# Reordering the last attention body, the key projection's banks and the experts' last row tiles

### What does this kernel compute?

```python
# attention part, per batch
h = einsum('ct,cd->dt', x, wcond[subject])          # conditioned input
xk, xv, xr, xg = (h + (shift(h) - h) * maa for maa in (k, v, r, g))
r, k, v, g = xr @ Wr.T, xk @ Wk.T, xv @ Wv.T, gelu(xg @ Wg.T)
y = chunked_decayed_attention(r, k, v)              # 16 heads, a state carried over chunks
x1 = x + (groupnorm(y) * ln_w + ln_b) * g @ Wo.T
# expert part, all 4096 rows
du = zX * lap_x(x1) + zY * lap_y(x1) + zR * x1 * (1 - x1)
gate, e = max, argmax of softmax(du @ Wr + br)      # one of 8 experts
pos = running count of the rows of e                # rows beyond CAP = 512 are dropped
out = x1 + gate * (relu(gate * du @ W1[e] + b1) @ W2[e] + b2)
```

### What was edited?

In the last bodies the transposes of batch 6 get four banks of their own and are issued together, then its logits, then Wo; the prefix of batch 6 follows Wo. The transposed values go to another tile. The router of batch 6 is split around residual and laplacian, and its scatter follows the vertical sums. The splits of the first expert weights move to other places. In every body the key projection takes banks 2, 3, 0, 1 for its first tile, the keys are evacuated ahead of the scaling of mixed tiles 10 and 11, and the last z_lo stands ahead of the third laplacian. In the experts the second half of the down product goes row tile by row tile, and each row tile gets bias and gate one right after the other.

```diff
         def dut_of(b, k):
-            return xw_flat[:, k * D:(k + 1) * D] if is_last(b) else dut[:, k % 2, :]
+            return kr[:, 1, k, :] if is_last(b) or is_before_last(b) else dut[:, k % 2, :]
         def transpose_bank(b, k):
-            return LOW[k] if is_last(b) else LOW[2 + k % 2] if is_before_last(b) else HIGH[k % 2]
+            if is_before_last(b):
+                return (LOW[2], LOW[3], HIGH[0], HIGH[1])[k]
+            return LOW[k] if is_last(b) else HIGH[k % 2]
         def logit_bank(b):
-            return HIGH[0] if is_last(b) else HIGH[3] if is_before_last(b) else HIGH[2]
+            return HIGH[0] if is_last(b) else LOW[0] if is_before_last(b) else HIGH[2]
         def prefix_bank(b):
-            return HIGH[1] if is_last(b) else LOW[3] if is_before_last(b) else LOW[1]
+            return HIGH[1] if is_last(b) else HIGH[3] if is_before_last(b) else LOW[1]
...
# PE, project
-                    for m in range(KT):
+                    order = (2, 3, 0, 1) if p == PK_ and tt == 0 else range(KT)
+                    for n, m in enumerate(order):
...
# PE, the body after batch 7
                     variance(b - 1, KT - 1)
-                    du_transpose(b - 2, 0)
-                    du_transpose(b - 2, 1)
-                    logits(b - 2, 0)
-                    du_transpose(b - 2, 2)
-                    logits(b - 2, 1)
-                    du_transpose(b - 2, 3)
-                    logits(b - 2, 2)
-                    logits(b - 2, 3)
-                    prefix(b - 2)
+                    for k in range(KT):
+                        du_transpose(b - 2, k)
+                    for k in range(KT):
+                        logits(b - 2, k)
                 if (b - 1).exists():
                     output_product(b - 1)
                 if is_last(b - 1):
+                    prefix(b - 2)
                     du_transpose_last(b - 1)
...
# PE, e_down
+                steps = [(0, r) for r in range(KT)] + [(1, r) for r in range(KT)]
+                if part == 1:
+                    steps = [(m, r) for r in range(KT) for m in (2, 3)]
...
# ACT, body
                     z_high(b - 1, 1)
-                    z_high(b - 1, 2)
                 if is_last(b - 1):
                     du_evac(b - 2)
+                if before:
+                    z_high(b - 1, 2)
                 if now:
+                    proj_evac(b, PK_, LOW)
                     h_scaled(b, 10)
                     h_scaled(b, 11)
-                    proj_evac(b, PK_, LOW)
...
# DVE, body
-                if is_last(b - 1):
-                    dve.wait_ge(s_pv, 16 * B)
-                    w_low(Step(0, 0), 0, 0)
                 if before:
                     z_low(b - 1, 1)
                     normalize(b - 1, KT - 1)
-                if is_last(b - 1):
-                    router(b - 2, 0)
...
+                if before:
+                    z_low(b - 1, 3)
                 if lap:
                     laplacian(b - 2, 2)
-                if before:
-                    z_low(b - 1, 3)
...
                 if is_last(b - 1):
-                    router(b - 2, 1)
+                    router(b - 2, 0)
+                    dve.wait_ge(s_scat, 64 * (B - 2) + N_ZERO)
                     for n in range(KT):
                         residual(b - 1, (n,))
                         laplacian_row(b - 1, n)
                     for n in range(KT):
                         laplacian_sum(b - 1, n)
+                    router(b - 2, 1)
                 if is_last(b - 2):
+                    dve.wait_ge(s_pv, 16 * B)
+                    w_low(Step(0, 0), 0, 0)
+                    router(b - 2, 0)
+                    router(b - 2, 1)
+                    dve.wait_ge(s_scat, 64 * B + N_ZERO)
                     w_low(Step(0, 0), 0, 1)
                     w_low(Step(0, 0), 1, 0)
-                    router(b - 2, 0)
-                    router(b - 2, 1)
...
# DVE, results
                 for r in range(KT):
                     dve.wait_ge(s_down, t.at(8, 4 * e + r + 1))
                     dve.tensor_tensor(res[:, e, r, :], HIGH[r][:], b2_sb[:, e, :], ALU.add).then_inc(s_b2, 1)
-                for r in range(KT):
                     dve.wait_ge(s_b2, t.at(8, 4 * e + r + 1))
                     dve.tensor_scalar(res[:, e, r, :], res[:, e, r, :], gate_e[:, e, r:r + 1], None,
...
# POOL, body
                 if is_last(b - 1):
-                    scatter(b - 2)
                     for n in range(KT):
                         vertical(b - 1, n)
+                    scatter(b - 2)
```

More of the change, by code:

```diff
@@ L513, in project @@
                             ins.then_inc(s_proj, 1)
-                        elif m == KT - 1:
+                        elif n == KT - 1:
                             ins.then_inc(s_used, 1)
@@ L527, in output_product @@
                         pe.wait_ge(s_mask, b.at(16, 16))
-                        if r == KT - 1:
-                            pe.wait_ge(s_rt, (b - 1).at(NR, RT_BANK))
                     for k in range(KT):
@@ L539, in du_transpose @@
                     pe.wait_ge(s_lap, b.at(20, 20))
-                if k >= 2:
-                    pe.wait_ge(s_dev, b.at(4, k - 1))
-                elif is_before_last(b):
+                if is_before_last(b):
                     if k == 0:
                         pe.wait_ge(s_st, (b + 1).at(5, 5))
-                    else:
-                        pe.wait_ge(s_pev, (b + 1).at(16, 16))
+                    elif k == 1:
+                        pe.wait_ge(s_pev, (b + 1).at(16, 16))
+                    else:
+                        pe.wait_ge(s_mask, (b + 1).at(16, 16))
+                elif k >= 2:
+                    pe.wait_ge(s_dev, b.at(4, k - 1))
                 else:
@@ L560, in du_transpose_last @@
                             pe.wait_ge(s_sd, b.at(4, 4))
-                        if n == 0 and k == 2:
-                            pe.wait_ge(s_dev, (b - 1).at(4, 4))
-                            pe.wait_ge(s_rt, (b - 1).at(NR, RT_PREFIX))
+                            pe.wait_ge(s_rt, (b - 1).at(NR, RT_BANK))
                         last = pe.transpose(transpose_bank(b, k)[:, r * P:(r + 1) * P], du[:, r, k * P:(k + 1) * P], ident)
@@ L571, in logits @@
                     if is_before_last(b):
-                        pe.wait_ge(s_mask, (b + 1).at(16, 16))
+                        pe.wait_ge(s_sd, (b + 1).at(4, 3))
                     elif not is_last(b):
@@ L587, in prefix @@
                     pe.wait_ge(s_pev, (b + 2).at(16, 4 * PG_ + 2))
+                elif is_before_last(b):
+                    pe.wait_ge(s_x1, (b + 1).at(4, 1))
                 pe.matmul(prefix_bank(b)[:, 0:E], tri, cnt[:], start=True, stop=False, skip_group_check=True)
@@ L810, in e_down @@
                     pe.wait_ge(s_wlo, t.at(4, 2 * e + 2))
-                for m in (2 * part, 2 * part + 1):
-                    pe.wait_ge(s_hlo, t.at(8, 4 * e + m + 1))
-                    for r in range(KT):
+                steps = [(0, r) for r in range(KT)] + [(1, r) for r in range(KT)]
+                if part == 1:
+                    steps = [(m, r) for r in range(KT) for m in (2, 3)]
+                for m, r in steps:
+                        if r == 0:
+                            pe.wait_ge(s_hlo, t.at(8, 4 * e + m + 1))
                         if m == 0 and not first:
@@ L959, in du_evac @@
                     if is_last(b):
-                        if k == 0:
-                            act.wait_ge(s_scat, 64 * (B - 1) + N_ZERO)
+                        act.wait_ge(s_log, (b - 1).at(4, k + 1))
+                    elif is_before_last(b):
+                        act.wait_ge(s_pv, 16 * B)
                     elif k >= 2:
@@ L1041, in body @@
                 if is_last(b - 1):
+                    lap_factor(b - 1, 0)
                     router_exp(b - 2)
-                    for n in range(KT):
+                    for n in range(1, KT):
                         lap_factor(b - 1, n)
                     top_edge(b - 1)
+                    w_high(Step(0, 0), 1, 0)
+                    w_high(Step(0, 0), 1, 1)
                 if is_last(b - 2):
@@ L1070, in body @@
                         lap_factor(b - 1, c)
-                        if c >= 2:
-                            w_high(Step(0, 0), c - 2, 0)
-                            w_high(Step(0, 0), c - 2, 1)
+                        if c == 2:
+                            w_high(Step(0, 0), 0, 0)
+                            w_high(Step(0, 0), 0, 1)
                     if c == KT - 1:
```

### What did one profiled run look like?

The page is one execution under the profiler, slowest core; times in us unless marked ns, Lnnn a source line. Parts: engine busy times, 40 slices in busy tenths (PEclk is TensorE's granted clock), DMA queues, the critical chain, the costliest instruction groups (busy, mean ns, idle before and its releaser), DMA issues.

```text
span 1075.5 us, 18234 instructions
## 1 busy us (share of the span) xinstructions
PE 973.8 (91%) x7232; PEld 734.7 (68%) x7232; DVE 717.5 (67%) x1441; ACT 500.7 (47%) x807; POOL 144.8 (13%) x106
## 2 busy tenths in 40 slices
PE   6889999999999999999999999999766399999992
PEld 2665786678677767767776776677545288888881
DVE  2775753793888488577938875794897446565541
ACT  3753752663475347337623843573361044444520
POOL 0003010000200010020001001100304103353522
PEclk9899999999999999999999999999787589999997
DMA  7008304002301410230042014002512254757643
GB/s 260 32 32 336 145 1 139 1 1 99 119 1 40 138 41 1 79 138 2 1 125 92 1 40 144 35 1 98 197 41 98 84 210 89 245 136 247 113 52 39
DMA packets 38978, 99.32 MB, mean 92 GB/s; under 512 B 5890, under 2 KB 6146, under 8 KB 34802
## 3 DMA queue, kind: packets, MB, share of 16 engines
q1 hardware_dynamic: 30034, 70.82, 19.1%
q0 software_dynamic: 8864, 27.40, 10.3%
HBM read 58.23 MB, written 35.78 MB: 87 GB/s over the span
## 4 chain that ended last, share of the span: by engine, by line
PE 63%; DVE 18%; ACT 8%; issue 4%; DMA 4%; SPq 1%; POOL 1%; ACTq 0%; DVEq 0%; POOLq 0%
PE bank L485 14%; PE bank L487 13%; PE bank L486 13%; PE bank L494 8%; PE bank L578 3%; DMA xw<-in_wcond 3%; PE bank L669 2%; PE bank L610 2%; ACT mix_hi L889 2%; DVE mixed_even L1175 2%; PE bank L655 2%; DVE zt L1377 2%; DVE mix_lo L1181 2%; ACT mixed_even L879 2%; PE bank L792 1%
## 5 line engine op out<-in xcount | busy, mean ns | idle before, releaser
L485 PE MATMUL bank<-mix_hi,p_hi 128*128 128x512 f32 x384 | 156.9, 408 | 12.6 <-DVE mix_lo L1181 8.3
L487 PE MATMUL bank<-mix_hi,p_lo 128*128 128x512 f32 x384 | 150.6, 392 | 0.0
L486 PE MATMUL bank<-mix_lo,p_hi 128*128 128x512 f32 x384 | 150.4, 392 | 0.0
L494 PE MATMUL bank<-xw 128*128 128x512 f32 x224 | 104.8, 605 | 3.0 <-DMA xw<-in_wcond 3.0
L1600 POOL TENSOR_TENSOR rdec<-kr,rpow 128x512 f32<-128x512 f32 x24 | 31.3, 1329 | 559.0 <-PE bank L578 473.1
L1331 DVE TENSOR_TENSOR att<-bank,decay 128x512 f32<-128x512 f32 x128 | 81.3, 681 | 22.2 <-PE bank L610 18.0
L485 PEld LDWEIGHTS bank<-mix_hi,p_hi 128*128 128x128 f32 x384 | 72.6, 189 | 34.3 <-DVE mix_lo L1181 13.4
L1650 POOL DMA_INDIRECT out_rows<-res,tok_i x32 | 68.3, 2134 | 142.3 <-DVE res L1548 135.0
L487 PEld LDWEIGHTS bank<-mix_hi,p_lo 128*128 128x128 f32 x384 | 72.4, 189 | 15.8
L486 PEld LDWEIGHTS bank<-mix_lo,p_hi 128*128 128x128 f32 x384 | 72.8, 190 | 12.6
L494 PEld LDWEIGHTS bank<-xw 128*128 128x128 f32 x224 | 39.8, 190 | 49.8 <-issue 41.0
(11 more groups left out here) (183 smaller groups left out, 2176.7 us busy)
## 6 DMA issues: line engine op xcount, KB each, us to landing
w_raw<-in_w SPq DMA_DIRECT2D x16, 1024.0 KB, 10.7
slots<-du POOLq DMA_DIRECT2D x8, 1032.0 KB
rows_sb<-slots SPq DMA_DIRECT2D x8, 1032.0 KB, 4.7
xw<-in_x SPq DMA_DIRECT2D x32, 256.0 KB, 3.0
xw<-in_wcond SPq DMA_DIRECT2D x32, 256.0 KB, 3.6
x1h<-in_x SPq DMA_DIRECT2D x8, 1024.0 KB, 4.9
out_rows<-x1h SPq DMA_DIRECT2D x8, 1024.0 KB
x1h<-x1h SPq DMA_DIRECT2D x16, 224.0 KB
```

Of the source, the lines that this page charges most:

```text
L485: pe.matmul(dst, lhs_hi, rhs_hi, start=start, stop=False)
L486: pe.matmul(dst, lhs_hi, rhs_lo, start=False, stop=False)
L487: return pe.matmul(dst, lhs_lo, rhs_hi, start=False, stop=stop)
L494: last = pe.matmul(dst[:], xw[:, 0, r, m * P:(m + 1) * P], xw[:, 1, r, :], start=r == 0, stop=r == KT - 1)
```

### What were the times without the change?

| what | before |
|---|---|
| median of 3 runs | 1081.4 us (1077.97 to 1082.67) |
| profiled execution, its own time | 1077.34 us |
| its span | 1075.5 us |
| PE busy | 973.8 us (91%) |
| DVE busy | 717.5 us (67%) |
| ACT busy | 500.7 us (47%) |
| POOL busy | 144.8 us (13%) |
| mean granted TensorE clock | 0.958 |
| granted clock, 796 to 814 us | 0.65 |
| granted clock, 814 to 819 us | 0.56 |
| granted clock, 819 to 828 us | 1.00 |

### Did it help?

| what | before | after |
|---|---|---|
| median | 1080.65 us (1077.97 to 1082.67, 4 runs) | 1065.17 us (1062.5 to 1065.87, 4 runs) |
| profiled execution, its own time | 1077.34 us | 1065.61 us |
| its span | 1075.5 us | 1063.8 us |
| PE busy | 973.8 us | 971.2 us |
| DVE busy | 717.5 us | 720.2 us |

The account below looks back on a forecast made before the run. It held the last batch's body bound not by matmuls but by waits and order ahead of Wo, then a serial tail. Terms: -8 (last bodies) - 3.5 (end) - 1.3 (bodies 2 to 7) = -12.8 us, 1068.5 us, range 1063.5 to 1074.

Parts of the forecast that it names:

- a first row 7 to 9 us earlier: Last batch's body: Wo can start at about 805 or 806 us, so its first row ends 7 to 9 us earlier.
- -8 us for the whole stretch: Last bodies: net of the earlier Wo, an unchanged 15 us from residual to sums, and about 0.7 us returned, -8 us.
- 0.7 us back: Between sums and last router: router part 1 of batch 6 and a w_lo now lie there, returning about 0.7 us.
- asked after the clock only ahead of Wo: Last body: gain depends on the clock staying up in shorter gaps; if low through Wo, rows take 5.1 us, not 2.8.
- about even: Last bodies: scatter 6 must land before the last slot write, expected to come out about even.
- the term that was mis-sized most: Bodies 2 to 7: earlier z_lo against a longer mixed-tile wait, net -0.2 us each, -1.3 us in all.
- The named wait of 1.08 us before Wo: Bodies 2 to 7: z_lo 3 ahead of a laplacian removes the 1.08 us wait before Wo.
- 0.85 was put: Bodies 2 to 7: key evacuation ahead of h_scaled 10 delays mixed tile 10, its 0.82 us wait growing by about 0.85.
- The bank order of the key projection: Every body: key banks 2 and 3 first, where there was no wait, worth 0.
- The end: Last expert: first row 2.1 us earlier, gate product about 2 us sooner, output adds 4 us earlier less contention, -3.5 us.

### Why was the prediction right in direction and near in size?

The prediction gave 1068.5 us (-12.8; from 1081.4 us its terms give 1068.6) with a range of 1063.5 to 1074; the kernel took 1065.17 us. Against the profiled executions (-11.7 us) the last bodies came out 2.7 us worse than forecast, the bodies up to the last variance 3.0 us better and the experts with their end 1.4 us worse. That the total is so near is in part luck, so it is judged step by step.

**The main cause: Wo starts sooner, in the last body and in the steady ones.** Nothing that TensorE multiplies was saved. Both gains come from the order on the two engines.

In the body of the last batch TensorE waited for transposes to be copied out and did the router's products. VectorE did the first router steps, for which it waited 4.54 us, ahead of the last two low parts (z_lo) that Wo needs; they ended at 813.66 and Wo started at 813.76. Taking routing and a 2.3 us weight split out from ahead of them brought Wo from 18.2 to 9.4 us behind the last variance. With these bodies alone as before, the kernel took 1068.43 us, ratio 0.9919 to the kernel before where the whole change gives 0.9854, and Wo stood at 18.2 us again. With the split alone put back, Wo started 2.23 us later, 0.1 us behind the last z_lo, and TensorE sat idle for 2.26 us in front of it; so 2.2 of the 8.75 us are the split and some 6.5 the routing. The prediction had this step right: it forecast a first row 7 to 9 us earlier, and measured from the last variance it ended 8.4 us earlier.

In the steady bodies Wo had waited 1.08 us for a z_lo that stood behind a laplacian on VectorE. With this z_lo alone put back, a body took 97.73 us instead of 96.3 and the kernel 1070.34 us, ratio 0.9942: over the six bodies from the third on that is an estimated 8.7 us (6 x 1.45), as large a gain as the last body's 8.75.

**The clock, where the prediction was too hopeful on one side.** It counted -8 us for the whole stretch from the last variance to the experts. Up to the transposes of the last batch it is -8.4; then 3.1 us came back, and -5.3 is left. It had expected 0.7 us back (its own terms, 3.9 + 2.3 - 1.4 - 4.5, give 0.3), for router steps and a weight split now on VectorE's path. They were not on it, as VectorE waited 2.91 us beyond them for the router logits of the last batch, which took 6.97 us at 1.2 GHz instead of 3.85 with the clock risen to 2.4 GHz. The prediction asked after the clock only ahead of Wo. The new order does not bring the slow logits of itself. With only the key evacuation put back they took 3.85 us, and then VectorE waited 1.77 us for the earlier scatter, which the prediction had called "about even"; with only the steady bodies' z_lo put back they took 4.40 us and that wait was 0.91 us. In four of the six kernels traced with the new last bodies they took 6.96 to 6.97 us. What decides between the two levels was not found; TensorE had idled 7.0 to 7.5 us ahead in every case. So the stretch is worth 5.0 to 5.3 us with the slow logits and the split in its new place, and 6.9 and 7.9 us in the two executions with faster ones (65.92 us before, 58.98 and 58.02 there).

**The steady bodies, the term that was mis-sized most.** The prediction had -0.2 us a body, -1.3 in all; measured was -1.0 us in most bodies (97.3 to 96.3), -4.5 us over five bodies and about -1.9 up to the last variance. Both mechanisms were right. The named wait of 1.08 us before Wo did go, and the wait for mixed tile 10, an input of the projection R, grew by 0.72 us where 0.85 was put. What was missed lies around the waits: TensorE's own rows in that stretch, from the wait in R to the end of Wo, became 0.33 us shorter once they ran into each other, and at the start of R 0.27 us of unlisted gaps went, as the keys were evacuated in time. In sum -1.08 - 0.33 - 0.27 + 0.72 = -0.96. Putting the z_lo alone back made a body 97.73 us, putting the key evacuation alone back 95.85: the z_lo is the whole gain of the steady bodies, and the key evacuation is a loss of 0.45 us a body. The bank order of the key projection was called worth 0; it was not run by itself, but the other two leave only 0.03 us a body for it.

**The end, right but charged elsewhere.** The prediction gave -3.5 us; the end itself brought -4.0 (20.48 to 16.48 us from the last matmul's start), in the way that was said: first row tile 2.1 us earlier, its gate not behind three more adds. It looked at the last expert only. In the seven before, the same order put the first add into the output earlier too, 3.7 us in five of them and 0.7 to 1.0 in two, onto the loads of weights and rows: landing of the rows went from 4.7 to 8.3 us, of the biases from 4.9 to 10.7, and TensorE lost 1.3 to 1.5 us to it. With the order used in the last expert alone, landings were 4.7 and 4.9 us again, the experts took 193.96 us instead of 195.44, and the kernel 1060.12 us; with the old order in all eight it took 1065.97 us beside the same runs of before. The Trainium skill (DMA: Bandwidth & Descriptors, "Issuing engines are not separate DMA queues") says that transfers started by GpSimd and by SyncE run on the same 16 DMA engines and interleave; this trace agrees, by those landing times.

**What stays open.** The medians differ by 15.5 us, the two profiled executions by 11.7, which lies just outside the interval of the ratio (13 to 19 us). The kernel before was timed 19 more times, beside the other kernels, with medians of 1077.11 and 1076.68 us; its four runs here, 1080.65, were some 3.5 us slower, and no trace shows why. Held against 1077, the 1065.17 us would be a gain of 12 us, but the changed kernel was not timed beside those runs. The first 236 us became 2.2 us longer. Of that 1.2 us arose ahead of the first product of a projection, where none of the changes acts, and is not explained; 0.6 us is the key evacuation in the first body (its waits in R, 4.11 us together, became one of 4.69) and 0.8 us the longer wait for mixed tile 10 right ahead of the cut, less 0.4 us in smaller gaps. The gain of the last bodies against the steady bodies' is known only to a microsecond or two, since the clock of the last logits differs by 3 us between executions, and each kernel was traced once.

### What carries over to other kernels?

Where a serial tail follows a dense loop, look for the work that stands in the instruction order ahead of the one product the tail waits for, on TensorE and on the engine that makes its inputs; 8.75 us came from order alone, of which 5.3 reached the experts. A wait that the profile lists can be worth more than its number: here 1.08 us before Wo were worth 1.45 us a body. An order that helps the last pass need not help those before it: results that come out early also start their transfers early, onto the loads of the next pass, so give the last pass its own order.

### What did the runs show of the hardware that was not expected?

- TensorE stayed at 1.2 GHz for 10.8 us in which it was busy for 10.6 (822.15 to 832.98), through 16 transposes and 32 products of the logits. Before, and with only the key evacuation put back, the granted clock was 0.50 over the same transposes and 0.93 over the logits. Of eight profiled kernels four had the slow logits.
- An indirect DMA that GpSimd prepares while VectorE splits weights takes longer. POOL's timeline of the changed kernel at the scatter of batch 6, while the split of 827.77 to 830.06 ran, and after it:

```profile
828.68 2.26 POOL L1625 DMA_INDIRECT slots<-xw,slot_i  x1 [7.92 <-DVE trash L1332]
831.25 0.97 POOL L1625 DMA_INDIRECT slots<-xw,slot_i  x1 [0.30 <-issue]
```

The first took 2.26 us, the next 0.97. With the split moved back to its old place, and nothing on VectorE during the scatter, the first took 1.00 us:

```profile
830.59 1.00 POOL L1626 DMA_INDIRECT slots<-xw,slot_i  x1 [7.93 <-DVE trash L1332]
```

So where the last logits are fast, an estimated 1.3 of the 1.77 us that VectorE waits for this scatter come from the split's new place. The Trainium skill (SBUF — State Buffer, "SBUF: two separate sides") says that VectorE and GpSimd share one pair of ports, held by one of them for a whole instruction, where VectorE runs a two-port mode, or has two SBUF inputs while GpSimd reads SBUF. The split has two SBUF inputs, so these rows agree with that if the preparation reads SBUF, which no trace here shows.
